# Setup of a graph kernel rewritten as two programs, with messages stored unscaled

### Which function is being tuned?

```python
# layer 0, the one that the change acts on (E = 103125 edges sorted by dst, N = 3125 nodes, D = 64, R = 8, H = 4)
h_t = log_map_zero(x)                                  # x times a factor of its norm
msg_t = sum over r of where(etype == r, h_t[src] @ rel_weight[r])     # E x H x 64
msg_h = exp_map_zero(msg_t)                            # msg_t times a factor of each head's norm
diff_t = log_map_zero(mobius_add(x[src], -x[dst]))
score = leaky_relu(einsum('ed,ehd->eh', diff_t, attn_vec[etype]))
alpha = segment_softmax(score, dst)
lam = 2 / (1 - C * |msg_h|^2 + 1e-6)
w = alpha * lam
num = segment_sum(w[..., None] * msg_h, dst); den = segment_sum(w, dst) + 1e-6
h_new = exp_map_zero(mean over heads of log_map_zero(project_to_ball(num / den)))
x = layernorm(x + h_new)
# layers 1 to 3: three further neighbour sums with degree scalings, two 64x64 products and layer norms
```

### What was edited?

Three things change.

- The seven setup functions become two programs, `prepare` and `tables`. Edge lists are loaded once, 1011 edges to a partition, split there into the fields that are needed and stored as two interleaved row tables; 19 gathers replace 42. The count of windows goes from a DVE comparison and reduction to 15 ACT Sign passes with accumulation. The gathers, transposes and breaks are spread over the loop that makes the message table.
- The message products take x and the weights as bf16 parts (three for x, three for the weights, stacked in pairs on 128 partitions), three bf16 matmuls for each float32 one. The norms are handled for two tiles at a time; half tiles go through three PSUM buffers.
- The messages are stored as the product left them, beside a coefficient for each head and its reciprocal (rows of 369 floats); `attention` multiplies the softmax weights by the coefficients once per block. The sums are cleared by POOL in the setup.

```diff
--- before
+++ after
 SQ = D + R * H
 PS = SQ + 1
-MSG0 = PS + H
+CF = PS + H
+MSG0 = CF + H
 ROW = MSG0 + MSG
...
-def walk(nc, g, s, name, row_len, lanes, cols, tile, tiles):
-def gather_rows(pool, jobs, landed):
-def items_layer0(nc, g, tile_of, rows):
-def segment_breaks(nc, g):
-def node_table(nc, g, attn_vec, xT, factor, row_jobs, tile_jobs):
-def message_table(nc, g, rel_weight, xT, factor):
-def items_matrix(nc, g, tile_of, rows):
...
+def prepare(nc, g, src, dst, et, attn_vec, rel_weight):
...
+            sp.wait_ge(parted, 4)
+            sp.dma_start(g.rows1_dram.rearrange("(p n) -> p n", p=LR), f1[:].rearrange("p a b n -> p (a b n)")).then_inc(stored, 16)
+            sp.dma_start(g.rows0_dram.rearrange("(p n) -> p n", p=LR), f2[:].rearrange("p a b n -> p (a b n)")).then_inc(stored, 16)
+            sp.wait_ge(stored, 32)
...
+            pool.memset(g.sums_flat[:], 0.0).then_inc(sums_cleared, 1)
...
+            pe.wait_ge(xs_ready, 1)
+            for n, q in enumerate(groups):
+                if n >= 2:
+                    pe.wait_ge(turned, n - 1)
+                for i in range(q, min(q + 4, NT)):
+                    for k in range(2):
+                        m = pe.transpose(pst[n % 2][:, i - q, k, :], xs[:, i, 2 * k:2 * k + 2].rearrange("p a d -> p (a d)"), g.ident_b[:])
+                m.then_inc(turn, 1)
+            pe.wait_ge(turned, len(groups))
+            pe.wait_ge(av_ready, 1)
+            for i in range(NT):
+                a = i % half * R * H
+                for k, part in enumerate((0, 0, 1)):
+                    m = pe.matmul(pd[:, i // half, a:a + R * H], g.xT[:, i, part, :], av_parts[:, k, :], start=(k == 0), stop=(k == 2))
+            m.then_inc(dots, 1)
...
+            for k in range(2):
+                act.dma_start(w32[k * D:(k + 1) * D].rearrange("i (r h o) -> i r h o", r=R, h=H),
+                              rel_weight.rearrange("r h i o -> i r h o")).then_inc(w_loaded, 16)
+            act.wait_ge(edges_loaded, 96)
+            act.copy(f2[:, :, 0, :], e_dst[:].rearrange("p (a n) -> p a n", n=PAIR)).then_inc(parted, 1)
+            act.wait_ge(x_loaded, 32)
+            act.copy(xs[:, :, 0], g.x[:]).then_inc(x1_ready, 1)
+            act.activation(sq[:], g.x[:], ACT.Square).then_inc(squared, 1)
+            act.copy(xs[:, :, 3], g.x[:])
+            act.wait_ge(rest_ready, 1)
+            act.copy(xs[:, :, 1], rest[:]).then_inc(x2_ready, 1)
+            act.activation(g.node[:, :, 0:D], g.x[:], ACT.Copy, scale=-2 * C)
+            act.wait_ge(rest2_ready, 1)
+            act.copy(xs[:, :, 2], rest[:]).then_inc(xs_ready, 1)
+
+            act.wait_ge(starts_ready, 1)
+            for c in range(CC):
+                a(act.activation(junk[:], start1[0:CI, :], ACT.Sign, bias=beside[:, c:c + 1], scale=-1.0, accum_out=signs[:, c:c + 1]))
+            act.sem_inc(signed, 1)
+            act.wait_ge(w_loaded, 32)
+            act.copy(g.wp[:, 0], w32[:]).then_inc(m1_ready, 1)
+            act.wait_ge(w_rest, 1)
+            act.copy(g.wp[:, 1], w32[:]).then_inc(m2_ready, 1)
+            act.copy(g.wp[0:D, 2], g.wp[0:D, 0])
+            act.wait_ge(w_rest2, 1)
+            act.copy(g.wp[D:P, 2], w32[D:P])
+            act.wait_ge(dots, 1)
+            for b in range(2):
+                k = min(half, NT - b * half)
+                act.copy(g.node[:, b * half:b * half + k, D:SQ].rearrange("p t (h r) -> p t r h", h=H),
+                         pd[:, b, 0:k * R * H].rearrange("p (t r h) -> p t r h", t=k, r=R))
+            atanh_ratio_scalar(act, n2[:], t[:], w1[:], n2_ready, norm_ready, ratio_ready, log_ready, 1)
...
+            v(dve.tensor_scalar(e_bits[:], e_src[:], P - 1, None, ALU.bitwise_and))
+            dve.tensor_copy(f1[:, :, 0, :], e_bits[:].rearrange("p (a n) -> p a n", n=P)).then_inc(parted, 1)
+            dve.wait_ge(parted, 2)
+            v(dve.tensor_scalar(e_bits[:], e_src[:], 7, None, ALU.logical_shift_right))
+            dve.scalar_tensor_tensor(f1[:, :, 1, :], e_dst[:].rearrange("p (a n) -> p a n", n=P), float(NT),
+                                     e_bits[:].rearrange("p (a n) -> p a n", n=P), ALU.mult, ALU.add).then_inc(parted, 1)
...
+            dve.wait_ge(signed, 1)
+            v(dve.tensor_scalar(g.tile_of1[:], signs[:], 0.5, 0.5 * WT, ALU.mult, ALU.add))
+            v(dve.tensor_tensor(row_of1[:], number1[:], g.tile_of1[:], ALU.subtract))
+            v(dve.tensor_scalar(row_of1[:], row_of1[:], float(EP // P - 1), None, ALU.min))
+            v(dve.tensor_copy(g.row_int1[:], row_of1[:]))
+            v(dve.tensor_copy(g.tile_int1[:], g.tile_of1[:]))
+            v(dve.tensor_scalar(g.tile_of1[:], g.tile_of1[:], float(CELLS), None, ALU.mult))
+            v(dve.tensor_scalar(g.tile_of0[:], g.tile_of0[:], float(P), None, ALU.mult))
+
+            dve.wait_ge(m1_ready, 1)
+            dve.tensor_tensor(w32[:], w32[:], g.wp[:, 0], ALU.subtract).then_inc(w_rest, 1)
+            dve.wait_ge(m2_ready, 1)
+            dve.wait_ge(m2_ready, 1)
+            dve.tensor_tensor(w32[:], w32[:], g.wp[:, 1], ALU.subtract).then_inc(w_rest2, 1)
...
+def tables(nc, g):
...
+    BATCH = 2
+    BATCHES = -(-NT // BATCH)
+    COPIES = (1, 3)
...
+        by_vector = lambda hf: hf % 5 in COPIES
+        vector_copies = lambda hf: sum(by_vector(k) for k in range(hf + 1))
+        TAB_AT, ITEMS_AT, TURN_AT, BREAKS_AT = 3, 12, 13, 18
...
+            for i in range(NT):
+                k = i % ROWS
+                sp.wait_ge(filled, i + 1)
+                sp.wait_ge(moved_dve, vector_copies(2 * i + 1))
+                sp.wait_ge(moved_act, 2 * i + 2 - vector_copies(2 * i + 1))
+                if i < ROWS:
+                    sp.wait_ge(masked, 1)
+                sp.dma_start(g.msg_dram[i * P * R:(i + 1) * P * R, :].rearrange("(p r) c -> p (r c)", r=R),
+                             row[:, k].rearrange("p r c -> p (r c)")).then_inc(row_stored[k], 16)
...
+            def gather(n):
+                if n < PC:
+                    pool.indirect_dma_start(
+                        out=g0[:, n].rearrange("p b n -> p (b n)"), out_offset=None, in_=g.rows0_dram.rearrange("(r n) -> r n", n=2 * PAIR),
+                        in_offset=bass.IndirectOffsetOnAxis(ap=g.row_int0[:, n:n + 1], axis=0)).then_inc(landed0, 16)
+                elif n < PC + CC:
+                    c = n - PC
+                    pool.indirect_dma_start(
+                        out=g1[:, c].rearrange("p b n -> p (b n)"), out_offset=None, in_=g.rows1_dram.rearrange("(r n) -> r n", n=2 * P),
+                        in_offset=bass.IndirectOffsetOnAxis(ap=g.row_int1[:, c:c + 1], axis=0)).then_inc(landed1, 16)
+
+            for k in range(BATCHES):
+                tiles = range(k * BATCH, last_of(k) + 1)
+                n, q = len(tiles), k % 2
+                for i in tiles:
+                    if i >= ROWS:
+                        pool.wait_ge(row_stored[i % ROWS], 16 * (i // ROWS))
+                    p(pool.tensor_copy(row[:, i % ROWS, :, 0:D], g.x[:, i, :].unsqueeze(1).to_broadcast([P, R, D])))
+                    p(pool.tensor_copy(row[:, i % ROWS, :, SQ:PS], g.node[:, i, SQ:NODE].unsqueeze(1).to_broadcast([P, R, 1])))
+                    p(pool.tensor_copy(row[:, i % ROWS, :, PS:CF], g.node[:, i, D:SQ].rearrange("p (h r) -> p r h", h=H)))
+                    gather(2 * i)
+                    gather(2 * i + 1)
+                pool.wait_ge(tanh_done, k + 1)
+                u, t = u_nrm[:, q, 0, 0:n], th[:, q, 0:n]
+                p(pool.tensor_tensor(u, t, t, ALU.mult))
+                p(pool.tensor_scalar(u, u, -1.0, 1.0, ALU.mult, ALU.add))
+                p(pool.tensor_scalar(u, u, 1e-06, 0.5, ALU.add, ALU.mult))
+                pool.sem_inc(u_ready, 1)
+                f = g.factor[:, k * BATCH:k * BATCH + n].unsqueeze(2).to_broadcast([P, n, R * H])
+                p(pool.tensor_tensor(a[:, q, 0:n], t, f, ALU.mult))
+                pool.wait_ge(inverted, k + 1)
+                p(pool.tensor_tensor(a[:, q, 0:n], a[:, q, 0:n], inverse[:, q, 1, 0:n], ALU.mult))
+                p(pool.tensor_tensor(a[:, q, 0:n], a[:, q, 0:n], inverse[:, q, 0, 0:n], ALU.mult))
+                pool.sem_inc(coef_ready, 1)
+                for j, i in enumerate(tiles):
+                    p(pool.tensor_copy(row[:, i % ROWS, :, CF:MSG0], by_rel(a[:, q, j])))
+                pool.wait_ge(coef_inverted, k + 1)
+                for j, i in enumerate(tiles):
+                    p(pool.tensor_copy(heads[:, i % ROWS, :, :, D + 1], by_rel(b[:, q, j])))
+                    p(pool.tensor_tensor(heads[:, i % ROWS, :, :, D], by_rel(b[:, q, j]), by_rel(inverse[:, q, 0, j]), ALU.mult))
+                    pool.sem_inc(filled, 1)
...
+            for hf in range(2 * NT):
+                i = hf // 2
+                if hf >= 3:
+                    pe.wait_ge(squared, hf - 2)
+                    done = vector_copies(hf - 3)
+                    pe.wait_ge(moved_dve, done)
```

(167 more changed lines are left out.)

452 lines of the change are left out of this document (193 added, 259 removed).

### What did one profiled run look like?

One profiled execution on the slowest core, in us unless ns is written; L12 is line 12 of the kernel. 1 busy time (PEld: TensorE's weight loads), 2 busy tenths in 40 slices (PEclk: granted clock), 3 DMA queues, 4 the chain that ended last, 5 costly groups with the idle time before them and its releaser, 6 DMA issues. The chain is left out here.

```text
span 1951.4 us, 33614 instructions
## 1 busy us (share of the span) xinstructions
PE 1424.6 (73%) x9767; PEld 1115.2 (57%) x9767; DVE 1568.9 (80%) x3357; ACT 870.6 (45%) x1676; POOL 1068.6 (55%) x1168
## 2 busy tenths in 40 slices
PE   1301999737778778888778787777877777578988
PEld 0201333226666666666666666666666665248978
DVE  6546577766989999999999998999999998855454
ACT  0000788824444554455544444455554453212640
POOL 0530254567777777777777777777777770000000
PEclk9755555555989999999999899999999998888999
DMA  1211254456556555656655555655656562730000
GB/s 42 29 34 46 106 212 184 200 179 174 166 169 184 171 172 169 183 169 171 180 172 166 167 167 164 178 167 171 180 171 172 169 173 48 290 140 2 2 2 18
DMA packets 95186, 275.97 MB, mean 141 GB/s; under 512 B 33173, under 2 KB 37566, under 8 KB 90490
## 3 DMA queue, kind: packets, MB, share of 16 engines
q0 software_dynamic: 57504, 164.51, 31.8%
q1 hardware_dynamic: 37512, 109.31, 14.5%
HBM read 191.11 MB, written 83.89 MB: 141 GB/s over the span
## 5 line engine op out<-in xcount | busy, mean ns | idle before, releaser
L778 POOL DMA_INDIRECT att_ring<-message_table,l_msg_col x864 | 929.9, 1076 | 286.8 <-issue 257.8
L811 PE MATMUL att_part<-att_val,att_oh 128*128 128x265 f32 x1728 | 499.6, 437 | 188.3 <-ACT att_oh L923 135.8
L811 PEld LDWEIGHTS att_part<-att_val,att_oh 128*128 128x128 f32 x1728 | 345.1, 210 | 282.8 <-ACT att_oh L923 196.2
L876 ACT CAST att_windows<-att_cnt 128x500 f32 x405 | 232.2, 573 | 583.2 <-PE att_cnt L831 567.8
L996 DVE TENSOR_TENSOR att_val<-att_ring,att_ex 128x1056 f32<-128x1056 f32 x216 | 269.6, 1248 | 0.0
L801 PE MATMUL att_xd<-l_node,att_ohT 128*128 x1728 | 249.5, 290 | 24.9 <-issue 23.0
L801 PEld LDWEIGHTS att_xd<-l_node,att_ohT 128*128 128x128 f32 x1728 | 222.2, 201 | 33.9 <-issue 33.3
L988 DVE TENSOR_TENSOR g_sums<-g_sums,att_part 128x265 f32 x432 | 183.2, 424 | 47.1 <-PE att_part L811 37.2
L831 PE MATMUL att_cnt<-att_cell_h,att_lane_h 128*128 128x100 bf16 x1620 | 220.9, 268 | 0.0
L519 PE MATMUL msg_pm<-msg_w,l0t_xT 64*128 64x512 f32 x200 | 174.4, 1066 | 32.0 <-DMA msg_w<-in_L_gnn_rel_weight 23.2
L831 PEld LDWEIGHTS att_cnt<-att_cell_h,att_lane_h 128*128 128x128 bf16 x1620 | 145.1, 116 | 34.1 <-issue 9.6
(11 more groups left out here) (344 smaller groups left out, 2046.6 us busy)
## 6 DMA issues: line engine op xcount, KB each, us to landing
matrix<-att_windows SPq DMA_DIRECT2D x81, 525.0 KB
message_table<-msg_row SPq DMA_DIRECT2D x25, 1460.0 KB, 4.9
tail_matrix<-matrix SPq DMA_DIRECT2D x8, 1950.0 KB, 21.8
att_ring<-message_table,l_msg_col POOLq DMA_INDIRECT x864, 3.3
tail_matrix<-matrix SPq DMA_DIRECT2D x2, 1975.0 KB, 17.6
att_brk<-breaks SPq DMA_DIRECT2D x27, 64.5 KB
att_some<-some_break SPq DMA_DIRECT2D x54, 0.5 KB
l0t_x<-in_x SPq DMA_DIRECT2D x1, 768.0 KB
```

Source lines behind the costliest of these rows:

```text
L778: pool.indirect_dma_start(out=ring[:, t % RING, j, :], out_offset=None, in_=g.msg_dram[:, :], in_offset=bass.IndirectOffsetOnAxis(ap=g.msg ...
L811: m = pe.matmul(part[j][:, 0:OUTC], oh32[:, p % 2, 2 * j + h, :], val[:, p % 2, 2 * j + h, :], start=(h == 0), stop=(h == 1))
L876: act.copy(windows[:, bass.ds(at, BANKW)], cnt[r % 2][:, 0:BANKW]).then_inc(evacuated, 1)
```

### How fast was the old version?

| what | value |
|---|---|
| median time of 3 runs | 1947.83 us (1945.4 to 1949.38) |
| the profiled execution: its own time, and its span | 1953.22 us, 1951.4 us |
| granted TensorE clock, mean | 0.849 of full speed |
| DVE, PE, POOL, ACT busy, share of the span | 80%, 73%, 55%, 45% |
| first instruction of `attention` that waits for the setup | 406.7 us |
| clearing of the sums by DVE in `attention`, L932 | 5.6 us |
| copy of x into the message rows by POOL, L496, 25 tiles | 33.0 us |
| DVE busy from 600 to 1500 us, in the main loop | 844.6 of 900 us |
| one edge-row gather of the setup on POOL, L291 | 0.98 to 1.06 us |
| the two DVE passes of the windows' walk over 108x11715 comparisons, L275 and L277 | 12.4 us each |

### Faster or slower?

The kernel now needs 7.6% less time.

The new kernel took 1800.93 us (median of 4 runs, 1796.87 to 1809.14) against 1948.61 us for the kernel before: a ratio of 0.9245, with a 95% interval of 0.9206 to 0.9284, or 147.7 us less. The profiled execution took 1809.14 us, with a span of 1807.2 us, the slowest of the four.

The account below looks back on a forecast made before the run. It took handoffs to bound the old first stage, PE at half clock the message table, and DVE, busy for 94%, the main loop. Terms: 1948 - 139 + 12 - 6 = 1815 us; it predicted 1812 us, between 1778 and 1850 us.

Parts of the forecast that it names:

- 139 us for the setup: Work ahead of the main loop: the main loop starts near 268 us instead of 406.7, 139 us sooner.
- first program was put at 90 us: Setup: the first stage becomes one program of loads, counting, Sign passes, parts and factor in sequence, 90 us.
- message loop at 178 us: Message table: four handoffs close each pair of tiles, 170 us, with 8 us for start and last store.
- The first stage was bound by handoffs between short programs: Old setup's first 203 us: no engine busy for over 108 us, so handoffs between short programs bound it.
- PE at 0.44 us for 512 columns: Message table: bf16 matmuls take PE 0.44 us per 512 columns, so 300 make some 130 us.
- ScalarE at 115 us: Message table: ACT's squares, copies, 25 pairs of table loads and small ones, 115 us, plus 25 us of norm waits.
- DVE at 125 us: Message table: DVE loses the scaling and gains copies, transposes and breaks, 125 us.
- The pair of tiles at 13 us: Message table: no engine has much slack and four handoffs close each pair, 13 us a pair, 170 us.
- Start and last store, put at 8 us: Message table: start and last store add 8 us to the 170 us of pairs.
- The main loop pays 12 us for the product: Main loop: one more 128x128 product a block, 0.45 us with its wait, 27 times, costs 12 us.
- gets 5.6 us back from the clearing of the sums: Main loop: it loses 5.6 us of clearing, entered as 6 us in the sum.
- DVE's 94%: Main loop: DVE is busy for 94%, and the added product was counted at its full 12 us.

### Why was the prediction right, and where it missed?

The main cause of the gain is the setup, all that comes ahead of the main loop: the main loop (the stage behind it that gathers messages by edge) starts at 263.1 us instead of 406.7, 143.6 us sooner in the traces, and 147.7 us is what the medians gained. The main loop itself took 1260.0 us before and 1259.3 us now. The 143.6 us have three parts, which add up:

- Edge work (fetching, splitting and transposing the edge lists): it held the path for 131.5 us before (61.4 us of 42 gathers, then 70.1 us of arithmetic, transposes and breaks with little beside them). In the new kernel it is 48.1 us by itself, measured with it put ahead of the loop, of which 18.0 us are hidden under the loop. It costs 30.1 us: 101.4 us gained, the main part, 83.4 of it because the work got lighter and 18.0 because it is hidden. Which of the rewrites made it lighter (19 gathers instead of 42, fields split once, arithmetic on fewer passes) was not tested one by one.
- Message loop: 212.2 us before, 158.2 us when nothing else runs beside it: 54.0 us gained. With the norms taken a tile at a time again the setup was 33.6 us longer. With float32 products again the loop was 21.8 us longer, but the first program, which then makes no bf16 parts, 19.4 us shorter: the bf16 products gain 2.4 us net. What storing the messages unscaled brings was not tested alone.
- First program (loads, counting of rows, bf16 parts, factors of the norms): 74.8 us against the 63.0 us that came ahead of the gathers before. It has taken in the splitting, the factor and the parts in bf16: 11.8 us lost.

The forecast of the total was right: 1812 us against 1800.9, and 139 us for the setup against 143.6. The setup's figure owes something to luck: its first program was put at 90 us and took 74.8, its message loop at 178 us and took 188.3, and the two misses offset each other. The terms of the sum give 1815 us, and no reason was given for the 3 us less. Step by step:

- The first stage was bound by handoffs between short programs: half right. No engine was the bound of the whole, but the path was one engine's work at a time, above all POOL's 42 gathers and then DVE's arithmetic, rather than the gaps between programs. In the 90 us for the new first program the reading of the weights' load failed. The profile put 23 us of idle time of PE down to it, and the prediction took them for the load's. The load was issued at 194.54 us and the first product ran at 199.70, so the load held PE for 5 us, and the rest was the breaks' stage before it. Doubled in the new kernel, the load was issued at 3.6 us and landed in 6.9 us, and its first use was at 56.4 us.
- PE at 0.44 us for 512 columns, 130 us in all: mis-sized. The products kept PE busy for 90 us, as its granted clock averaged 0.77 of full speed in the loop and not 0.50 throughout, and ScalarE waited for it for 26.2 us in all. With float32 products PE did bind the loop: 186 us busy of 210, at a clock of 0.50 throughout, and ScalarE waited for it for 70.5 us.
- ScalarE at 115 us with 25 us of waits for the norms: 116.7 us busy, and 23.2 us of that wait. DVE at 125 us: 125.9 us. The pair of tiles at 13 us: 13.5, from the Tanh passes at 89.0 and 250.7 us, though the 13 us were not added up from the engines' terms, of which the longest, ScalarE's 140 us, makes 10.8 us a pair. Start and last store, put at 8 us, took 13. These carried the forecast. The trace has each of ScalarE's table loads at 1283 ns, 0.02 us behind the pass before it, and the next pass starts 0.01 us behind the load where it has nothing else to wait for. The Trainium skill, page ScalarE: Activation LUTs, section What ACT_TABLE_LOAD costs, has the load at about 1283 ns, the same for every set, and a drain of about 1380 ns besides. On the load the trace agrees; the drain does not show in it, and a switch cost 1.3 us here.
- The main loop pays 12 us for the product that applies the coefficients to the softmax weights, and gets 5.6 us back from the clearing of the sums, 6 us more in all: missed, by about as much as executions differ. The loop took 1260.0 us before and 1259.3 us now, and without the product the kernel's median was 1801.6 us, no less. The step read DVE's 94% as the only bound. POOL issues 32 gathers a block at 1.08 us with 0.30 us of issue behind each, 44.2 us, and the median block is 44.4 us long without the product and 44.4 to 44.8 us with it. From the first gather to the end of the last it is 1196.1 us without the product, and 1193.3 to 1201.7 us in four traces with it (the new kernel and three others with the same main loop): for POOL's stretch that is a few us at most and not 12. What the product costs the whole loop is not known better, as it took 1245.7 us in the one trace without the product and 1248.8 to 1259.3 us in the four with it. The first addition also comes 80.4 us after the loop's start before and 79.6 us now, so the clearing gave back 0.8 us: with it gone DVE waits longer for the first gathers instead, 24.2 us against 13.0.
- That DVE had no room to give is nearly true all the same: with 0.83 us more for DVE a block, 22.4 us in all, the kernel took 1822.7 us, 20 to 22 us more than the new one, and with 0.87 us more for POOL 1822.0 us, 17 to 21 us more. So either engine lengthens the loop by most of what it gets, and DVE's load and POOL's are less than half a microsecond a block apart.

What stays open: the kernel with float32 products had a median of 1817.3 us, 16.4 us above the new one, and its trace shows a setup only 2.4 us longer. Some 5 us of the other 14 lie in how runs differ, as two kernels with the very main loop of the new one are 5 us longer beyond their setup too. Where the rest arises in the runs that were not profiled isn't known.

### What carries over to other kernels?

An engine that issues gathers is occupied for longer than the profile's page says: add the issue time behind each to the busy time before deciding which engine sets a loop, and compare that sum with the length of one period. A term of 12 us in a loop of 1260 is as large as the spread between executions: one trace of each kernel can't settle it. Make setup work lighter before hiding it: fewer gathers and fields split once brought 131.5 us down to 48.1, and merging those into a busy loop hid only 18. Idle time that a row puts down to a load may be much longer than the load: look up when it was issued.

### What did the runs show of the hardware?

- An indirect gather of 128 rows of 1476 bytes occupied POOL for 0.95 to 2.03 us, 1.08 us in the mean of 864 in the new kernel and 0.96 us in the median, with 0.30 us to the next issue. The Trainium skill, page DMA: Bandwidth & Descriptors, section SWDGE vs HWDGE vs iDMA, says that for DMAs issued from GpSimd a software core computes the descriptors; that POOL is held for each gather, while the 16 DMA engines are busy for only 60% from 600 to 1500 us of the kernel before, agrees with it.
- A float32 matmul of 512 columns over 64 rows kept PE busy for 0.88 us in the loop at half clock (175.7 us for 200); three bf16 ones over 128 rows came to 0.92 us at a mean clock of 0.77 (89.6 us for 293 records of 300). The three bf16 ones were no cheaper than the one that they replace, although their clock was the higher one.
- With float32 products PE was busy for 186 of 210 us and its granted clock stayed at 0.50, that is 1.2 GHz, throughout; with bf16 products it was busy for 96 of 188 us and the clock averaged 0.77.
